# Six of eight experts on dispatched tokens, two on all tokens: a two-layer transformer on one core

## The chip, the core and the metric

The kernel runs on one core of a Trainium2 chip. The metric is the device time of one launch in microseconds (us). A core has a matrix engine (TensorE, "PE" in the profile), a vector engine (VectorE, "DVE"), an activation engine (ScalarE, "ACT"), a general processor (GpSimd, "POOL") and a queue engine (SyncE, "SP"). Each runs its own list of instructions in order, and they meet only at semaphores. SP and POOL also issue DMA transfers; a DMA counts 16 on its semaphore when its data has landed.

## The reference, cut to what matters

Two layers over 2048 tokens (2 x 1024) of width 128, each an attention part and a feed-forward part, with a residual and a layernorm after each part. The change lies in the first layer's feed-forward part, a mixture of eight experts. Each token goes to its two best experts, an expert takes 512 tokens at most, and what is over that is dropped:

```
E = 8; K = 2; N = 2048; capacity = K * N // E          # 512
topv, topi = top_k(softmax(xt @ wg), K)
topv = topv / sum(topv)
pos = ...                                              # place of the token in its expert's queue
valid = pos < capacity
gate = topv * valid
disp = zeros((E, capacity, M)).at[topi, pos].add(xk)   # 512 rows of 128 for each expert
h = relu(einsum('ecm,emh->ech', disp, w1) + b1)        # M = 128, H = 512
y = einsum('ech,ehm->ecm', h, w2) + b2
out = sum(gate[..., None] * y[topi, pos], axis=1)
```

What follows is `layernorm(x + out)`, an attention with 16 heads whose mask comes from a hash of the head's vectors, and a second feed-forward part with eight gated experts on all tokens.

## The kernel before

**Stages.** The first layer's recurrent part (`mixing`) lasts to about 114 us. The router (`route`) picks two experts per token. The mixture (`experts`, in `layer0_rest`) runs to 316 us. Then come one batch's attention (`attend`), the other batch's attention joined with the last feed-forward part, and that part's rest. Tokens stand in 4 chunks of 512; a chunk is 4 tiles of 128 tokens, one token on each partition.

**The dense mixture.** All eight experts are applied to all 2048 tokens, and a gate that is zero for unchosen experts weighs their outputs. There are `STEPS = NC * E` = 32 steps; step `q` is chunk `q // 8` with expert `q % 8`. Weights and tokens are held as two f16 parts each (`w0h`, `w0l`; `xh`, `xl`), and a product takes three matmuls. A step has four pieces:

- `hidden_tensor` (L924, PE): 12 matmuls of 512 columns into four PSUM banks.
- `hidden_scalar` (L962, L963, ACT): per bank one Relu to `h32` and one to `hh` (f16).
- `low_vector` (L980, DVE): `hl = h32 - hh`, four instructions.
- `out_tensor` (L937, PE): 48 matmuls of 128 columns; then `out_vector` (L989, DVE) adds gate times output to `moe`, four instructions.

PE's list is `hidden(q+1)`, then a slot `beside(q, 0)`, `out(q)`, `beside(q, 1)`. The slots carry the small work that leads to attention: for chunk c, whose steps end at `q = 8c + 7`, the layernorm (`pj.stats`, `pj.rsqrt` on POOL, `pj.norm`), the transposes (`turn_x`), the q and v projections (`qkv`, `take_qkv`) and the hash terms; then the first batch's hash scale and bits (`longest_heads`, `scales`, `bits_first`, `bits_last`, `lift`) and the rows for the first group of heads (`prepare`, `turn_sides`, `take_q`, `take_k`). All of it for the first batch (chunks 0 and 1) stands beside dense steps of chunks 1 to 3. Attention's first scores are L1970; its exponentials (L1789, 128x1024, ACT) set its pace.

**The router.** After the last logits DVE runs a chain of small instructions (L753 to L788): two best experts, running counts per expert from two matmuls (L816, L817), gates. `hidden(0)` and `hidden(1)` run on PE meanwhile; `hl` of step 0 stands behind the chain in DVE's list.

**Queues.** SP issues all transfers and has nothing to do between 112 us and the end of the mixture. POOL is nearly idle there. The order of each engine's list is written out by hand.

## Time and profile before

| | us |
|---|---|
| median of 3 runs | 829.74 (829.54 to 831.36) |
| the profiled execution, whole | 829.6 |
| its span from the first to the last instruction | 828.1 |
| to the router's first instruction | 114.4 |
| router, up to the first matmul of `out(0)` | 114.4 to 127.0 |
| mixture and the work beside it | 127.0 to 316.4 |
| first batch's attention | 316.4 to 465 |
| second batch's attention and last feed-forward part | 465 to 780 |
| rest | 780 to 828.1 |

Over the span PE is busy for 756.3 us, ACT for 606.9, DVE for 576.7 and POOL for 66.3. The page shows the granted clock of PE as a share of full speed. PE's busy time does not mean that it runs at its peak, since matmuls overlap; what a stage is worth is read from the start of one step to the start of the next.

### The profile page before, as it was taken

To read this page: it belongs to the slowest core of one execution; us is meant where nothing else is said; L and a number is where in the kernel's file an instruction comes from. 1 tells how busy PE (TensorE), PEld (TensorE's weight loads), DVE (VectorE), ACT (ScalarE), POOL (GpSimd) and SP (SyncE) were. 2 spreads that over 40 slices of the span, in tenths; PEclk is the share of its full clock that TensorE was granted. 3 is DMA by queue.
4 is the path that set the end of the run, shared out by engine and by line. 5 is a ranking of instruction groups with operands and counts; after the bars stand their busy time and mean duration, and the time that the engine had idled before them with its cause. 6 is when DMAs were issued, how large, how long until landed. Compare 5 with 4: busy or idle time off the path is not lost.

```text
span 828.1 us, 14772 instructions
## 1 busy us (share of the span) xinstructions
PE 756.3 (91%) x5339; PEld 376.7 (45%) x5339; DVE 576.7 (70%) x1215; ACT 606.9 (73%) x951; POOL 66.3 (8%) x79
## 2 busy tenths in 40 slices
PE   5698868999999888989986999999999999999996
PEld 2465637777776664323222233343333334444442
DVE  3999677687968975455563667666667678776775
ACT  5656447788888766999996878878878876556553
POOL 2534311000101001000000000000000000000000
PEclk9999979999999999999998999999999999999998
DMA  7200000000000002112110000000000000000000
...
DMA packets 18109, 14.52 MB, mean 18 GB/s; under 512 B 1093, under 2 KB 14840, under 8 KB 18040
## 3 DMA queue, kind: packets, MB, share of 16 engines
...
## 4 chain that ended last, share of the span: by engine, by line
PE 45%; issue 7%; ACT 6%; DVE 3%; POOLq 0%; POOL 0%; DVEq 0%; ACTq 0%
PE pb L2459 16%; PE pb L1976 10%; PE pb L2479 8%; ACT ex_scores L1789 6%; PE pb L1970 5%; PE pb L1518 2%; PE pb L1958 1%; DVE w1l L1834 1%; PE pb L1387 1%; DVE w1h L1832 0%; PE pb L2334 0%; DVE x L1828 0%; DVE fd_hl L2424 0%; DVE ex_scores L2412 0%; DVE ks L1429 0%
## 5 line engine op out<-in xcount | busy, mean ns | idle before, releaser
L1789 ACT ACTIVATE ex_scores<-pb 128x1024 f32<-128x1024 f32 x256 | 243.9, 1038 | 22.4 <-PE pb L1970 21.2
L1976 PE MATMUL pb<-ex_scores,va 128*32 128x512 f32 x1024 | 138.0, 612 | 0.0
L962 ACT ACTIVATE h<-pb,cols 128x512 f32<-128x512 f32 x128 | 89.6, 700 | 36.7 <-issue 17.4
L980 DVE TENSOR_TENSOR hl<-h,hh 128x512 f16<-128x512 f32 x128 | 87.4, 706 | 31.4 <-ACT hh L963 30.4
L2459 PE MATMUL pb<-xh,w1h 128*128 128x512 f16 x256 | 97.1, 379 | 0.7 <-DVE ex_scores L2412 0.5
L2459 PE MATMUL pb<-xh,w1l 128*128 128x512 f16 x256 | 97.0, 379 | 0.0
L2459 PE MATMUL pb<-xl,w1h 128*128 128x512 f16 x256 | 97.0, 379 | 0.0
L937 PE MATMUL pb<-w0h,hh 128*128 128x128 f16 x512 | 89.4, 222 | 2.2 <-DVE hl L980 2.2
L963 ACT ACTIVATE hh<-pb,cols 128x512 f16<-128x512 f32 x128 | 90.1, 704 | 0.0
L937 PE MATMUL pb<-w0l,hh 128*128 128x128 f16 x512 | 89.3, 221 | 0.0
L937 PE MATMUL pb<-w0h,hl 128*128 128x128 f16 x512 | 89.2, 221 | 0.0
L2424 DVE TENSOR_TENSOR fd_hl<-ex_scores,fd_hh 128x512 f16<-128x512 f32 x128 | 87.2, 681 | 0.1
L1970 PE MATMUL pb<-qT,kT 32*128 32x512 f32 x512 | 65.5, 501 | 18.9 <-ACT ex_scores L1789 12.5
L2412 DVE SCALAR_TENSOR_TENSOR ex_scores<-ex_scores,pb 128x512 f32<-128x512 f32 x61 | 41.9, 687 | 56.5 <-ACT ex_scores L2381 55.9
L2387 ACT ACTIVATE fd_hh<-ex_scores 128x512 f16<-128x512 f32 x128 | 79.7, 622 | 1.6 <-DVE ex_scores L2407 1.5
L2375 ACT ACTIVATE ex_scores<-pb 128x512 f32<-128x512 f32 x67 | 40.0, 597 | 51.9 <-PE pb L2459 51.9
L2407 DVE SCALAR_TENSOR_TENSOR ex_scores<-pb,ex_scores 128x512 f32<-128x512 f32 x67 | 46.3, 691 | 34.7 <-PE pb L2459 26.7
L2381 ACT ACTIVATE ex_scores<-pb 128x512 f32<-128x512 f32 x61 | 36.4, 597 | 42.1 <-PE pb L2459 42.1
L1970 PEld LDWEIGHTS pb<-qT,kT 32*128 32x128 f32 x512 | 24.8, 183 | 82.5 <-ACT ex_scores L1789 50.6
L937 PEld LDWEIGHTS pb<-w0h,hh 128*128 128x128 f16 x512 | 50.8, 99 | 5.5 <-DVE hl L980 2.7
L937 PEld LDWEIGHTS pb<-w0l,hh 128*128 128x128 f16 x512 | 50.9, 99 | 3.0
L937 PEld LDWEIGHTS pb<-w0h,hl 128*128 128x128 f16 x512 | 50.8, 99 | 0.0
...
## 6 DMA issues: line engine op xcount, KB each, us to landing
raw<-in_L_ffn_w_dram SPq DMA_DIRECT2D x16, 256.0 KB, 5.9
at_raw<-in_L_ffn_Wg_dram SPq DMA_DIRECT2D x8, 256.0 KB, 2.7
at_raw<-in_L_ffn_Wu_dram SPq DMA_DIRECT2D x8, 256.0 KB, 3.0
at_raw<-in_L_ffn_Wd_dram SPq DMA_DIRECT2D x8, 256.0 KB, 3.7
x<-in_L_attn_x_dram SPq DMA_DIRECT2D x4, 256.0 KB, 3.1
out_dram<-moe SPq DMA_DIRECT2D x4, 256.0 KB, 2.3
w_v<-in_L_attn_W_value_dram SPq DMA_DIRECT2D x1, 256.0 KB, 4.2
w_k<-in_L_attn_W_key_dram SPq DMA_DIRECT2D x1, 256.0 KB, 3.9
```

The costliest lines, as they stand in the source:

```text
L937: last = nc.tensor.matmul(out_bank(q)[:, tok], lhs[:, q % 2, k, tok], rhs[:, e, w2], start=(k == 0 and j == 0), stop=(k == HC - 1 and j == 2))
L962: nc.scalar.activation(h32[:, k, :], hid_bank(k), ACT.Relu, scale=1.0 / W_SCALE, bias=b1)
L963: nc.scalar.activation(hh[:, q % 2, k, :], hid_bank(k), ACT.Relu, scale=1.0 / W_SCALE, bias=b1).then_inc(hh_ready, 1)
L980: nc.vector.tensor_tensor(hl[:, q % 2, k, :], h32[:, k, :], hh[:, q % 2, k, :], ALU.subtract).then_inc(hl_ready, 1)
L1789: nc.scalar.activation(ex_of(u)[:, 2 * pair:2 * pair + 2, :], slot(n), ACT.Exp).then_inc(exp_done, 1)
L1970: nc.tensor.matmul(slot(u * PAIRS + pair)[:, i, :], kT[part, G % 2, kt * P:(kt + 1) * P], qT[part, G % 2, half * CH:(half + 1) * CH], star ...
L1976: last = nc.tensor.matmul(ps[h * AUG:(h + 1) * AUG, :], va[:, G % 2, kt, h, :], ex_of(u)[:, h, :], start=(kt == 0), stop=(kt == GT - 1))
L2387: nc.scalar.activation(hh[:, k, :], h32[:, k % 2, :], ACT.Copy).then_inc(hh_ready, 1)
L2407: nc.vector.scalar_tensor_tensor(out=h32[:, k % 2, :], in0=ps, scalar=1.0 / W_SCALE, in1=silu[:, k % 2, :], op0=ALU.mult, op1=ALU.mult).th ...
L2424: nc.vector.tensor_tensor(hl[:, k, :], h32[:, k % 2, :], hh[:, k, :], ALU.subtract).then_inc(hl_ready, 1)
L2459: last = nc.tensor.matmul(ps, lhs[:, bass.ds(e, 1), w], rhs[:, x], start=(i == 0), stop=(i == 2))
L2479: last = nc.tensor.matmul(sum_ps(c), w[:, bass.ds(e, 1), wd], h[:, k, :], start=False, stop=False, skip_group_check=True)
```

## The change

Experts 0 and 1 stay dense: 8 steps (4 chunks, 2 experts). For experts 2 to 7 the router also works out a row number for each of a token's two choices. POOL sends every token twice, by 32 indirect DMAs (128 rows of 512 bytes each, 64 KB), into a table `sent` in device memory with 512 places for each of the six experts; choices that are dense or dropped go to spare rows behind them. SP first fills the places with zeros (early in the kernel), and when all 32 have landed loads the table one expert at a time. Six sparse steps follow, one per expert, each with 512 rows. Ahead of its step a block is turned by four PE transposes (`turn_sent`), split by ACT (`high_sent`) and DVE (`low_sent`, two instructions). Its output is not added to `moe` but copied (one DVE instruction) and stored by SP in `returned`. When all six are stored POOL gathers both outputs of each token by 32 more indirect DMAs, eight for each chunk, and DVE adds them with their weights (`collect`). So a chunk's sum is complete only behind the last sparse step, and the work that stood in the slots beside dense steps now follows it. Chunks 2 and 3 are collected at the start of attention, whose `turn_x` and `qkv` for chunk 2 move two head steps (`kt`) later. A few semaphores of DVE are merged into one, with no change of order.

```diff
+DENSE = 2
+SPARSE = E - DENSE
+ROWS = SPARSE * CAP
...
+        sp.wait_ge(consts_ready, 1)
+        sp.dma_start(g.sent[0:ROWS, :].rearrange("(a p) c -> p a c", p=P),
+                     resting[:, :].rearrange("p (a c) -> p a c", a=1).broadcast_to([P, ROWS // P, C])).then_inc(w_in, 16)
...
+        for e in range(DENSE, E):
+            last = nc.vector.scalar_tensor_tensor(out=upto[:, e, :, :], in0=upto[:, e, :, :], scalar=float((e - DENSE) * CAP - 1),
+                                                  in1=keep[:, e, :, :], op0=ALU.add, op1=ALU.mult)
+        nc.vector.tensor_reduce(kept, keep[:, DENSE:E, :, :].rearrange("p e k t -> p k t e"), AX.X, ALU.add)
+        link(last)
+        link(nc.vector.tensor_reduce(place, upto[:, DENSE:E, :, :].rearrange("p e k t -> p k t e"), AX.X, ALU.add))
+        link(nc.vector.scalar_tensor_tensor(out=left, in0=kept, scalar=1.0, in1=spare[:, :, :], op0=ALU.subtract, op1=ALU.mult))
+        nc.vector.tensor_tensor(to_row, place, left, ALU.subtract).then_inc(routed, 1)
+        nc.vector.tensor_copy(from_row, place).then_inc(routed, 1)
...
+    def scatter(pool):
+
+        pool.wait_ge(routed, ROWS_BACK)
+        for t in range(NT):
+            for k in range(TOPK):
+                nc.gpsimd.indirect_dma_start(
+                    out=g.sent[:, :], out_offset=bass.IndirectOffsetOnAxis(ap=to_row[:, k, t:t + 1], axis=0),
+                    in_=g.x0[:, t, :], in_offset=None).then_inc(scattered, 16)
+
+    def gather(pool, c, tiles):
+        for i in tiles:
+            for k in range(TOPK):
+                t = c * TPC + i
+                nc.gpsimd.indirect_dma_start(
+                    out=g.collected[c][:, i, k, :], out_offset=None, in_=g.returned[:, :],
+                    in_offset=bass.IndirectOffsetOnAxis(ap=from_row[:, k, t:t + 1], axis=0)).then_inc(g.collected_in[c % 2], 16)
...
+    STEPS = FULL + SPARSE
+    expert = lambda q: q % DENSE if q < FULL else q - FULL + DENSE
...
+    def sync(sp):
+        sp.wait_ge(ro.scattered, 16 * NT * TOPK)
+        for j in range(SPARSE):
+            sp.dma_start(cm.dispatched[j], g.sent[j * CAP:(j + 1) * CAP, :].rearrange("(t p) c -> p t c", p=P)).then_inc(sent_in, 16)
+            sp.wait_ge(sent_in, 16 * (j + 1))
+        for j in range(SPARSE):
+            sp.wait_ge(out_used, FULL + j + 1)
+            sp.dma_start(g.returned[j * CAP:(j + 1) * CAP, :].rearrange("(t p) c -> p t c", p=P),
+                         cm.expert_out[j % 2].rearrange("p (t c) -> p t c", t=TPC)).then_inc(returned_in[j % 2], 16)
+
+    def turn_sent(pe, j):
+        pe.wait_ge(sent_in, 16 * (j + 1))
+        if j >= 2:
+            pe.wait_ge(sent_l_ready, j - 1)
+        for i in range(TPC):
+            last = nc.tensor.transpose(sent_bank(j)[:, i * P:(i + 1) * P], cm.dispatched[j][:, i, :], g.ident[:, :])
+        last.then_inc(sent_turned, 1)
+
+    def high_sent(act, j):
+        act.wait_ge(sent_turned, j + 1)
+        nc.scalar.activation(sent_h(j), sent_bank(j), ACT.Copy).then_inc(sent_h_ready, 1)
+
+    def low_sent(dve, j):
+        dve.wait_ge(sent_h_ready, j + 1)
+        chain(dve, g.dve_step, g.dve_steps)(nc.vector.tensor_copy(sent_T(j), sent_bank(j)))
+        nc.vector.tensor_tensor(sent_l(j), sent_T(j), sent_h(j), ALU.subtract).then_inc(sent_l_ready, 1)
...
+        if q >= FULL:
+            return sent_h(q - FULL), sent_l(q - FULL)
+        cols = slice(q // DENSE * CH, (q // DENSE + 1) * CH)
+        return g.xh[:, cols], g.xl[:, cols]
+
     def hidden_tensor(pe, q):
-        c, e = q // E, q % E
-        x = slice(c * CH, (c + 1) * CH)
-        if c == 0:
+        e = expert(q)
+        xh, xl = tokens_of(q)
+        if q >= FULL:
+            pe.wait_ge(sent_l_ready, q - FULL + 1)
...
                 hidden_tensor(pe, q + 1)
             beside(pe, q, 0)
+            if FULL <= q + 2 < STEPS:
+                turn_sent(pe, q + 2 - FULL)
             out_tensor(pe, q)
...
+            if FULL <= q + 2 < STEPS:
+                high_sent(act, q + 2 - FULL)
...
+        if q >= FULL:
+            j = q - FULL
+            if j >= 2:
+                dve.wait_ge(returned_in[j % 2], 16 * (j // 2))
+            nc.vector.tensor_scalar(cm.expert_out[j % 2], out_bank(q), 1.0 / W_SCALE, None, ALU.mult).then_inc(out_used, 1)
+            return
+        c, e = q // DENSE, expert(q)
...
+            if FULL <= q + 2 < STEPS:
+                low_sent(dve, q + 2 - FULL)
...
             pj.consts(pool, cm)
+            ro.scatter(pool)
             pr.clear(pool)
+            for i in range(2):
+                pool.wait_ge(ex.returned_in[i], 16 * SPARSE // 2)
+            ro.gather(pool, 0, range(TPC))
+            ro.gather(pool, 1, range(2))
             pj.rsqrt(pool, 0)
+            ro.gather(pool, 1, range(2, TPC))
             pj.hash_terms(pool, 0)
+            ro.gather(pool, 2, range(2))
             pj.rsqrt(pool, 1)
+            ro.gather(pool, 2, range(2, TPC))
             pj.hash_terms(pool, 1)
             pj.hash_root(pool, 0)
-            pj.rsqrt(pool, 2)
+            ro.gather(pool, 3, range(TPC))
...
+            ex.scalar(act, ro.beside_scalar)
+            pj.take_x(act, 0, pb[:, 6, :])
+            pj.take_x(act, 1, pb[:, 1, :])
...
             ex.vector(dve, beside)
+            pj.collect(dve, 0)
+            pj.stats(dve, 0)
+            pj.norm(dve, 0)
+            pj.take_qkv(dve, 0, 0, pb[:, 7, :])
+            pj.take_qkv(dve, 0, 1, pb[:, 0, :])
+            pj.collect(dve, 1)
+            pj.stats(dve, 1)
+            pj.reduce_terms(dve, 0)
+            pj.norm(dve, 1)
+            pj.take_qkv(dve, 1, 0, pb[:, 2, :])
+            pj.take_qkv(dve, 1, 1, pb[:, 3, :])
+            pj.reduce_terms(dve, 1)
+            pj.longest_tokens(dve, 0)
+            pj.longest_heads(dve, 0, pb[:, 7, :])
+            pj.scales(dve, 0)
+            pj.take_scales(dve, 0, pb[:, 7, :])
+            pj.bits_first(dve, 0)
+            pj.bits_last(dve, 0)
+            pj.lift(dve, 0, pb[:, 7, :])
+            pr.prepare(dve, 0)
+            for half in range(T // CH):
+                pr.take_q(dve, 0, half, pb[:, 2 * half, :])
+                pr.take_k(dve, 0, half, pb[:, 2 * half + 1, :])
...
             ex.tensor(pe, beside)
+            pj.turn_x(pe, 0, pb[:, 6, :])
+            pj.qkv(pe, 0, 0, pb[:, 7, :])
+            pj.qkv(pe, 0, 1, pb[:, 0, :])
+            pj.turn_x(pe, 1, pb[:, 1, :])
+            pj.qkv(pe, 1, 0, pb[:, 2, :])
+            pj.qkv(pe, 1, 1, pb[:, 3, :])
+            pj.turn_longest(pe, 0, pb[:, 7, :])
+            pj.spread_scales(pe, 0, pb[:, 7, :])
+            pj.counts(pe, 0, pb[:, 7, :])
+            pe.wait_ge(pj.qkv_used, 4)
+            for half in range(T // CH):
+                pr.turn_sides(pe, 0, half, pb[:, 2 * half, :], pb[:, 2 * half + 1, :])
...
+    def collect(dve, c):
+        dve.wait_ge(g.collected_in[c % 2], 16 * TPC * TOPK * (c // 2 + 1))
+        for k in range(TOPK):
+            for i in range(TPC):
+                t = c * TPC + i
+                last = nc.vector.scalar_tensor_tensor(
+                    out=g.moe[:, t, :], in0=g.collected[c][:, i, k, :], scalar=g.gate_down[:, TOPK + k, t:t + 1],
+                    in1=g.moe[:, t, :], op0=ALU.mult, op1=ALU.add)
+            link(dve)(last)
...
+                pj.collect(dve, 2)
+                pj.stats(dve, 2)
+                pj.collect(dve, 3)
+                pj.norm(dve, 2)
...```

POOL, from the constants of the projection on. The kernel before: `qs`, `ks` and `va` are cleared, then the two small operations of each chunk's layernorm and hash follow (`pj_rs`, `ctx`).

```order
L1232 MEMSET pj_half 16x1
L1467 MEMSET qs 128x1024
L1468 MEMSET ks 128x1024
L1469 MEMSET va 128x2048
L1471 MEMSET qs 128x32
L1472 MEMSET ks 128x32
L1473 MEMSET ks 128x32x2
L1474 MEMSET va 128x64
L1237 TENSOR_TENSOR pj_rs<-pj_vare,minus_half 128x4
L1242 TENSOR_TENSOR ctx<-q,pj_bcast 128x4x128
```

The changed kernel, from the same place: `sent_rows<-x,rest` are the indirect DMAs that send, `hT<-returned_rows` those that gather chunks 0 and 1.

```order
L1317 MEMSET pj_half 16x1
L879 DMA sent_rows<-x,rest 7168x128 x32
L1560 MEMSET qs 128x1024
L1561 MEMSET ks 128x1024
L1562 MEMSET va 128x2048
L1564 MEMSET qs 128x32
L1565 MEMSET ks 128x32
L1566 MEMSET ks 128x32x2
L1567 MEMSET va 128x64
L887 DMA hT<-returned_rows,gate_down 128x128 x12
L1322 TENSOR_TENSOR pj_rs<-pj_vare,minus_half 128x4
L887 DMA hT<-returned_rows,gate_down 128x128 x4
```

The 32 sends stand ahead of the clears, and the 12 first gathers ahead of the first `pj_rs`.

DVE, around the end of chunk 0's last step. The kernel before: `pj_stats` to `pj_vare` and `x<-moe` are the chunk's layernorm, `hl` and `moe<-pb` belong to dense steps.

```order
L980 TENSOR_TENSOR hl<-h,hh 128x512 x4
L989 SCALAR_TENSOR_TENSOR moe<-pb,gate_down,moe 128x128 x4
L1260 BN_STATS pj_stats<-moe 128x6 x4
L1263 BN_AGGR pj_mv<-pj_stats 128x2 x4
L1265 TENSOR_SCALAR pj_vare<-pj_mv 128x4
L980 TENSOR_TENSOR hl<-h,hh 128x512 x4
L989 SCALAR_TENSOR_TENSOR moe<-pb,gate_down,moe 128x128 x4
L1271 TENSOR_SCALAR x<-moe,pj_mv,pj_rs 128x128 x4
L980 TENSOR_TENSOR hl<-h,hh 128x512 x4
L989 SCALAR_TENSOR_TENSOR moe<-pb,gate_down,moe 128x128 x4
```

The changed kernel, from the last sparse block's preparation (`xT`) to the same layernorm; `w_k<-pb` and `w_v<-pb` are the copies of sparse outputs.

```order
L1076 TENSOR_TENSOR hl<-h,hh 128x512 x4
L991 COPY xT<-pb 128x512
L992 TENSOR_TENSOR xT<-xT 128x512
L1084 TENSOR_SCALAR w_v<-pb 128x512
L1076 TENSOR_TENSOR hl<-h,hh 128x512 x4
L1084 TENSOR_SCALAR w_k<-pb 128x512
L1084 TENSOR_SCALAR w_v<-pb 128x512
L1348 SCALAR_TENSOR_TENSOR moe<-hT,gate_down,moe 128x128 x8
L1355 BN_STATS pj_stats<-moe 128x6 x4
L1358 BN_AGGR pj_mv<-pj_stats 128x2 x4
L1360 TENSOR_SCALAR pj_vare<-pj_mv 128x4
```

The layernorm stood between dense steps, and now stands behind the last sparse output and the eight additions of `collect`.

## Rows read from the trace of the kernel before

**Rows 1.** Busy time by stretch: length, busy us (instructions) per engine, PE clock, DMA.

```profile
164.25:316.42 152.17, 144.12 (x1597) 106.59 (x1594) 123.57 (x319) 119.61 (x203) 8.24 (x6) 0.99 0.01 2
```

**Rows 2.** PE by time: start us, us, engine, line, operands; [idle before <- releaser].

```profile
164.25 0.38 PE L924 MATMUL pb<-xh,w0h 128*128 128x512 f16 x1
...
169.52 0.38 PE L924 MATMUL pb<-xh,w0h 128*128 128x512 f16 x1
...
172.11 0.22 PE L937 MATMUL pb<-w0h,hh 128*128 128x128 f16 x1
...
316.42 0.51 PE L1970 MATMUL pb<-qT,kT 32*128 32x512 f32 x4 [1.65 <-PEq L1013]
```

**Rows 3.** ACT and DVE by time, in the same dense step.

```profile
170.42 0.69 ACT L962 ACTIVATE h<-pb,cols 128x512 f32<-128x512 f32 x1 [0.54 <-issue]
...
174.42 0.73 ACT L963 ACTIVATE hh<-pb,cols 128x512 f16<-128x512 f32 x1
175.18 0.69 DVE L980 TENSOR_TENSOR hl<-h,hh 128x512 f16<-128x512 f32 x1 [0.46 <-ACT hh L963]
175.79 1.12 DVE L989 SCALAR_TENSOR_TENSOR moe<-pb,gate_down,moe 128x128 f32<-128x128 f32 x4
```

**Rows 4.** DVE by time, in the router's chain.

```profile
118.22 0.18 DVE L764 TENSOR_TENSOR gap<-top 128x16 f32<-128x16 f32 x1
...
122.12 0.43 DVE L774 SCALAR_TENSOR_TENSOR keep<-upto,onehot 128x256 f32<-128x256 f32 x1
...
124.40 3.93 DVE L980 TENSOR_TENSOR hl<-h,hh 128x512 f16<-128x512 f32 x6
```

**Rows 5.** DMA issues: size of one, median us from issue to landing.

```profile
x<-in_L_attn_x_dram SPq DMA_DIRECT2D x4, 256.0 KB, 3.1
out_dram<-moe SPq DMA_DIRECT2D x4, 256.0 KB, 2.3
z<-in_L_attn_W_key_dram SPq DMA_DIRECT2D x1, 64.0 KB, 2.5
```

**Rows 6.** SP's queue by time: one DMA issue, and how long it holds the queue.

```profile
2.02 0.25 SPq L206 DMA_DIRECT2D rows<-n_L_attn_time_decay_dram  x1
```

**Rows 7.** POOL by time, and DVE beside one of its products.

```profile
178.52 1.39 POOL L1237 TENSOR_TENSOR pj_rs<-pj_vare,minus_half 128x4 f32<-128x4 f32 x1 [32.27 <-DVE pj_vare L1265]
206.36 1.77 POOL L1242 TENSOR_TENSOR ctx<-q,pj_bcast 128x512 f32<-128x512 f32 x1 [26.45 <-DVE v L1288]
...
317.84 1.01 POOL L1237 TENSOR_TENSOR pj_rs<-pj_vare,minus_half 128x4 f32<-128x4 f32 x1 [46.98 <-DVE pj_vare L1265]
...
206.31 3.58 DVE L980 TENSOR_TENSOR hl<-h,hh 128x512 f16<-128x512 f32 x4
```

**Rows 8.** Busy time in DVE's stretches of one chunk's statistics, norm, and projection take.

```profile
176.94:178.45 1.51, 1.51 (x23) 1.26 (x22) 1.44 (x10) 1.51 (x4) 0.00 (x0) 1.00 0.05 11
182.10:183.22 1.12, 1.12 (x15) 0.77 (x14) 1.10 (x5) 1.12 (x3) 0.00 (x0) 1.00 0.00 0
242.81:243.70 0.89, 0.89 (x6) 0.39 (x4) 0.88 (x5) 0.32 (x1) 0.00 (x0) 1.00 0.00 0
```

**Rows 9.** Busy time in DVE's six stretches, hash terms to prepared rows: first, sum.

```profile
255.23:257.60 2.37, 0.55 (x3) 0.06 (x1) 2.30 (x6) 2.37 (x5) 0.00 (x0) 1.00 0.00 0
...
sum 11.81, PE 6.68 PEld 2.99 DVE 10.88 ACT 11.81 POOL 0.00; mean PE 1.11 PEld 0.50 DVE 1.81 ACT 1.97 POOL 0.00
```

**Rows 10.** PE and ACT by time: four transposes, one projection pair, one PSUM copy.

```profile
110.39 1.11 PE L795 MATMUL pb<-ident,x 128*128 128x128 f32 x4 [4.59 <-DVE x L490]
...
321.77 2.08 PE L1387 MATMUL pb<-pj_w_T,x 128*128 128x256 f32 x4
327.02 1.13 PE L1387 MATMUL pb<-pj_w_T,x 128*128 128x256 f32 x4
...
320.59 0.63 ACT L1253 ACTIVATE x<-pb 128x512 f32<-128x512 f32 x1
```

**Rows 11.** ACT by time at attention's start.

```profile
324.51 3.77 ACT L1789 ACTIVATE ex_scores<-pb 128x1024 f32<-128x1024 f32 x4 [1.46 <-PE pb L1970]
```

203 lines of the change are left out of this document (82 added, 121 removed).

## The prediction, made before the changed kernel ran

> **What bounds the kernel now.** I read the busy time by stretch, then PE by time inside one dense step, then the other engines in the same step. In the mixture PE is busy for 144 of 152 us at full clock [rows 1], more than DVE or ACT. A step is 5.27 us from one `hidden` to the next: 2.59 of `hidden`, 2.68 of `out` [rows 2]. ACT and DVE run beside it: ACT's first Relu of a step starts 0.90 us after `hidden` does, its last ends at 5.63, DVE's fourth `hl` ends at 6.35 [rows 2, 3]. So PE sets the pace, and ACT and DVE have slack only because PE is always one step ahead. The work in the slots is hidden; whatever is moved out of them is paid in full.
>
> **What goes.** 32 steps become 14. Eighteen steps at 5.27 us are 95 us of PE time. The rest of the sum is what comes back, so I follow the new program by time, on the clock of the profiled execution (829.6 us whole), up to attention's first scores, which were at 316.4 [rows 2].
>
> **1. The router.** Ahead of `gate` DVE gets six small products, two sums over experts, and three small instructions; one more stands behind it. The nearest small instruction is 0.18 us, one on 256 elements 0.43 [rows 4]. Six at about 0.12 back to back, two at 0.38 and four at 0.2 with their waits come to 2.1 us. `hl` of step 0 stands behind that in DVE's list and PE waits for it, so this is on the path; row numbers are ready at 122.6 + 1.8 = 124.4. The twelve instructions can't cost less than nothing or more than 12 x 0.43 = 5 us.
>
> **2. The sends.** This is the term that decides, and the trace has no indirect DMA and none issued by POOL. Call its time on POOL c. From below: SP's queue issues a DMA in 0.25 us [rows 6]. From above: if one had to land before the next starts, a 64 KB transfer takes 2.5 us [rows 5]. Between them, since POOL's own processor must work out 128 addresses, the nearest rows are POOL's shortest vector operations with real work, 1.01 and 1.39 us for four elements a partition [rows 7]. I take their mean, c = 1.2. Then 32 sends end at 124.4 + 38.4 = 162.8, the last lands 2.5 later, and SP's first load takes 3.1 [rows 5]: block 0 is there at 168.4. What hides this is the eight dense steps. `hidden(7)` started at 164.25 [rows 2] and moves by step 1 to 166.35; the first `turn_sent` stands right behind it, at 169.0. So there are 0.6 us to spare, and the sends are hidden up to c = 1.22; beyond that each 0.1 costs 3.2 us. The later loads, one after another at some 3.5 us, are ahead of steps twice as long. The clears of `qs`, `ks`, `va` wait behind the sends on POOL and are wanted only 100 us later. The zero fill is 1.5 MB in a stretch in which nothing waits for DMA, and the places are needed 90 us later: nothing.
>
> The Trainium skill, DMA: Bandwidth & Descriptors, section Latency and other measured facts, gives about 1 us as the first-byte latency of a DMA issued by GpSimd; with c = 1.0 the sum below would be 2.4 us less.
>
> **3. Sparse steps.** The preparation is not free: `hidden(q+1)` now waits for `low_sent`, which stands in DVE's list behind the fourth `hl` of the step before, and on ACT behind that step's eighth Relu. From the start of a `hidden`: ACT's last Relu ends at 5.63, `high_sent` takes about 0.6, the two DVE instructions 0.69 each, handovers 0.1 [rows 3, 10]: 7.7 us to the next `hidden`, where PE alone would need 5.27 and four transposes, 0.7 (1.11 at half clock [rows 10]). Six iterations at 7.7 put `hidden(13)` at 166.35 + 46.2 = 212.6. Its last `hl` is 6.35 later, `out(13)` takes 2.7: 221.7. The copy, 0.8, SP's issue and the store, 2.7 [rows 5]: POOL may gather from 225.3.
>
> **4. The way back.** Chunk 0 takes eight gathers and a landing, 8c + 2.5 = 12.1: 237.4. From there, in us behind that point, with PE at half clock since it has been idle (transposes 1.11, a projection pair 2.08 instead of 1.13 [rows 10]): `collect`, twice 1.12 [rows 3]; statistics 1.5, POOL's power 1.4, norm 1.1 [rows 7, 8]: 6.4. Transposes, ACT copy 0.63, projection, take 0.89: 11.1; the second pair 13.2. Then two lists run side by side. DVE: `collect(1)`, 2.25 and 1 for the product of POOL beside it, statistics 1.5, and it is at 18.0. POOL: the product 1.8, four gathers 4.8 that stand ahead of `rsqrt(1)`, the power 1.4: 21.2, and POOL is later. Norm, transposes, copy, two projections and takes: 29.1. The six stretches from the hash terms to `prepare` are 11.8 [rows 9], 1.0 for POOL's second product, 2.1 for the matmuls and the root between them: 44.0. Four sets of transposes and a last copy, 5.1: 49.1. Some 25 handovers at 0.08 and the end of the block, 0.5: 51.6. First scores at 237.4 + 51.6 = 289.0, against 316.4: **27.4 us earlier**. Of the gathers twelve lie on this path, so c counts 12 times here; the others lie beside it.
>
> **5. Attention's start.** DVE now begins with two `collect`, the statistics and norm of chunk 2: 4.5 + 1.5 + 1.1 = 7.1 us. PE's slot for `turn_x(2)` came to 5.4 us after the first scores (the place of L1387 at 321.8 [rows 2, 10]), so PE waits 1.7 there; ACT idled for 1.46 at that same place before [rows 11], for the projection that now comes later. I take 1.0 us net. Behind it everything is as before.
>
> **Sum.** 829.6 - 27.4 + 1.0 = **803.2**. The profiled execution is 0.1 us under the median, which I leave out.
>
> **The rivals.**
>
> A. *The sends are longer than their cover, because they meet DVE.* The trace shows the two engines in each other's way: beside POOL's product of 1.77 us four `hl` take 3.58 instead of 4 x 0.69 at most [rows 3, 7]. If each send had to wait out one `hl` (0.69), c would be 1.9 during the dense steps: 32 x (1.9 - 1.22) = 22 us, 825. Against it: a send reads one number a partition, and the gathers run when DVE mostly waits. On this stands the Trainium skill, SBUF — State Buffer, sections SBUF: two separate sides and Who interferes with whom: descriptors of a GpSimd DMA can't be written while DVE runs a two-port copy, and 620 ns become 3100. The page names `tensor_copy` and `tensor_scalar` as the culprits, and says of `tensor_tensor` that it takes only the read interface. By it the `hl` wouldn't hold the writes, and the few two-port copies beside the sends would; at 3.1 us each the sends would end 60 us late and the kernel be slower. No run here shows either yet. Chance 0.14.
>
> B. *Slower: POOL has one DMA under way at a time.* Each send and gather then costs its whole trip, 2.5 us. The sends pass their cover by 32 x (2.5 - 1.22) = 41 us, PE stands still in front of the first `turn_sent`, and the way back grows by 12 x 1.3 = 16: 860. It decides from 32(c - 1.22) + 12(c - 1.2) = 26.4, c = 1.8. For it: that no row shows POOL's queue. Against it: SP issues several in a row without waiting for any. Chance 0.17, with all other cases above c = 1.8.
>
> C. *Sparse steps are bound by PE after all*, if `low_sent` slips ahead or the loads come early: 6.0 instead of 7.7 us, six times, 10 us less: 793. Against it: the lists are fixed. Chance 0.07.
>
> D. *The change doesn't shorten the stage as said*: the path behind the last step is half as long again (25 us), since none of its some 25 handovers has cover: 828, no difference. Chance 0.06.
>
> **How the numbers follow.** The forecast, c from 0.9 to 1.35 and the path within 5 us, has chance 0.56 and gives about 798 to 812. For the low end c = 0.25: seven to eight gathers' worth on the path, 8 to 11 us, 792. The high end takes in A and D and stops short of B: 832. Faster by over 0.2% (1.7 us, about what a measurement of this kernel can tell from no change): the forecast, C, most of A and some of D, 0.80; within: 0.03; slower: B, 0.17.
>
> **What would show it.** In the changed profile: DMA issues of POOL about 1.2 us apart, the last of 32 near 163; `hidden(7)` near 166 and no gap in front of the first `turn_sent`; sparse `hidden` 7.7 us apart; POOL's first gather near 225; first scores near 289. A gap of PE near 169 means c is over 1.22. A first gather on time with late scores means that step 4 is too short, and gathers over 1.2 us apart while DVE waits mean that c is not DVE's doing. The forecast is wrong if either the sends or the path behind the last store takes 25 us more.

## The result, and the profile after

The changed kernel took **806.43 us** (median of three runs, 803.24 to 808.26) where the kernel before took 829.74: a ratio of 0.971 (95% interval 0.966 to 0.976). The profiled execution is the longest of the three, 808.26 us.

The page of the kernel after, its busy times (PEld is PE's loading of weights) and its strips of 40 slices (20.2 us each; each digit is tenths):

```profile
span 806.5 us, 12388 instructions
PE 677.3 (84%) x4283; PEld 315.1 (39%) x4283; DVE 529.6 (66%) x1109; ACT 525.2 (65%) x813; POOL 127.5 (16%) x145
PE   5797867987712369989886999999999999999996
PEclk9889979999975559999996999999999999999999
POOL 2623216740046510000000000000000000000000
```

PE lost 79 us of work against the page before (756.3 to 677.3), but the span lost only 21.6. The hole is in the strips: in slices 12 to 14 (222 to 282 us) PE does one to three tenths of a slice, at half clock from the 13th, while POOL works. That is the way back from the experts to attention, which before lay in the slots beside dense steps.

The router. DVE's rows (start us, us, line, operation, output and input; in brackets the idle time before, and what ended it), answering to [rows 4]:

```profile
121.91 0.42 DVE L790 SCALAR_TENSOR_TENSOR keep<-upto,onehot 128x256 f32<-128x256 f32 x1
122.37 0.70 DVE L793 SCALAR_TENSOR_TENSOR upto<-upto,keep 128x32 f32<-128x32 f32 x6
122.99 0.47 DVE L795 TENSOR_REDUCE logit<-keep 128x32 f32<-128x192 f32 x1
...
124.21 0.17 DVE L800 CAST gate_down<-logit 128x32 uint32<-128x32 f32 x1
...
126.29 1.29 DVE L1076 TENSOR_TENSOR hl<-h,hh 128x512 f16<-128x512 f32 x2
```

From `keep` to the first `hl` it is 4.38 us; before it was 122.12 to 124.40, 2.28. The router costs 2.10 us more.

The sends (POOL), the block loads (SP's queue), the first transposes of a block (PE) and the Relus around them (ACT), answering to [rows 2, 3, 5]:

```profile
125.64 1.28 POOL L879 DMA_INDIRECT sent_rows<-x,rest  x1 [14.27 <-issue]
127.22 1.19 POOL L879 DMA_INDIRECT sent_rows<-x,rest  x1 [0.30 <-issue]
128.72 1.50 POOL L879 DMA_INDIRECT sent_rows<-x,rest  x1 [0.30 <-issue]
130.53 0.96 POOL L879 DMA_INDIRECT sent_rows<-x,rest  x1 [0.30 <-issue]
...
167.53 0.96 POOL L879 DMA_INDIRECT sent_rows<-x,rest  x1 [0.30 <-issue]
```

```profile
169.77 3.01 SPq L970 DMA_DIRECT2D hx<-sent_rows  x2
```

```profile
172.51 1.08 PE L982 MATMUL pb<-ident,hx 128*128 128x128 f32 x4 [3.58 <-DMA hx<-sent_rows]
```

```profile
167.07 0.69 ACT L1056 ACTIVATE h<-pb,cols 128x512 f32<-128x512 f32 x1 [0.54 <-issue]
...
178.18 0.69 ACT L1056 ACTIVATE h<-pb,cols 128x512 f32<-128x512 f32 x1 [3.96 <-PE pb L1016]
...
185.92 0.69 ACT L1056 ACTIVATE h<-pb,cols 128x512 f32<-128x512 f32 x1 [2.53 <-issue]
```

A send holds POOL for 0.96 us and the next starts 0.30 later: 1.26 each. Eight of the 32 took 1.08 to 1.50, together 2.7 us over that, and the train lasted from 125.64 to 168.49. PE stood still for 3.58 us in front of the first `turn_sent`. The first Relu of step 8 came 11.11 us after that of step 7; from there the steps are 7.75 apart.

The way back: the first gather (POOL), the first `collect` (DVE), the first scores and the first piece of attention that waits (PE), answering to [rows 2, 7, 10]:

```profile
229.09 0.99 POOL L887 DMA_INDIRECT hT<-returned_rows,gate_down  x1 [56.53 <-DMA returned_rows<-w_v]
230.39 0.95 POOL L887 DMA_INDIRECT hT<-returned_rows,gate_down  x1 [0.30 <-issue]
```

```profile
240.43 2.31 DVE L1348 SCALAR_TENSOR_TENSOR moe<-hT,gate_down,moe 128x128 f32<-128x128 f32 x8 [14.42 <-DMA hT<-returned_rows,gate_down]
```

```profile
289.77 0.50 PE L2065 MATMUL pb<-qT,kT 32*128 32x512 f32 x4 [1.21 <-PEq L1118]
...
293.95 1.94 PE L2071 MATMUL pb<-ex_scores,va 128*32 128x512 f32 x8
296.97 1.09 PE L1473 MATMUL pb<-ident,x 128*128 128x128 f32 x4 [1.09 <-DVE x L1366]
```

First scores come 26.65 us earlier than at 316.42 [rows 2], but the execution ends only 21.3 us earlier. So 5.3 us are given back behind them, at two places. To find them I compare the sixteen places where attention turns an output (L1958 before, L2053 after), which are the same work in both: from first scores to the first of them it is 24.40 us before and 27.42 after (+3.0); from the eighth to the ninth, where the second batch begins, 32.56 and 34.81 (+2.25). The first, eighth and ninth of them, in before and in after:

```profile
340.82 0.66 PE L1958 MATMUL pb<-ident,x 128*128 128x128 f32 x4
...
446.03 0.66 PE L1958 MATMUL pb<-ident,x 128*128 128x128 f32 x4 [0.82 <-DVE x L1828]
...
478.59 0.66 PE L1958 MATMUL pb<-ident,x 128*128 128x128 f32 x4
```

```profile
317.19 0.65 PE L2053 MATMUL pb<-ident,x 128*128 128x128 f32 x4
...
422.42 0.66 PE L2053 MATMUL pb<-ident,x 128*128 128x128 f32 x4 [0.82 <-DVE x L1920]
...
457.23 0.66 PE L2053 MATMUL pb<-ident,x 128*128 128x128 f32 x4
```

Between the first and the eighth, and from the ninth to the end, the two agree within 0.25 us. At both places PE is at half clock, and for longer than before. The windows (length, busy us of PE, PEld, DVE, ACT and POOL with instructions, PE clock, DMA share, GB/s), first of after, then of before:

```profile
292.00:302.00 10.00, 7.70 (x36) 2.20 (x40) 7.22 (x34) 7.00 (x9) 2.07 (x2) 0.50 0.39 126
425.50:438.40 12.90, 9.14 (x42) 2.22 (x43) 3.23 (x14) 7.75 (x8) 1.03 (x1) 0.50 0.01 4
```

```profile
320.50:324.00 3.50, 3.50 (x16) 1.40 (x8) 0.04 (x1) 2.55 (x4) 0.00 (x0) 0.54 0.54 187
450.70:457.10 6.40, 4.33 (x24) 0.98 (x24) 3.00 (x14) 4.57 (x5) 1.03 (x1) 0.50 0.00 1
```

### The profile page after: what moved, and what is told of

Its sections match the earlier page's. It is cut to its first block, busy times and chain, and to the rows that moved or that the text cites. A ratio compares the mean times of both kernels' runs of the same rounds, so it can differ in the third digit from the quotient of the medians.

```text
span 806.5 us, 12388 instructions
## 1 busy us (share of the span) xinstructions
PE 677.3 (84%) x4283; PEld 315.1 (39%) x4283; DVE 529.6 (66%) x1109; ACT 525.2 (65%) x813; POOL 127.5 (16%) x145
## 2 busy tenths in 40 slices
PE   5797867987712369989886999999999999999996
POOL 2623216740046510000000000000000000000000
## 4 chain that ended last, share of the span: by engine, by line
PE 47%; issue 7%; ACT 6%; DVE 4%; POOLq 0%; POOL 0%; DVEq 0%; ACTq 0%
PE pb L2552 17%; PE pb L2071 11%; PE pb L2572 9%; PE pb L2065 5%; ACT ex_scores L1881 5%; PE pb L1611 2%; PE pb L2053 1%; DVE w1l L1925 1%; DVE moe L1348 1%; PE pb L1482 1%; DVE w1h L1924 0%; PE pb L2427 0%; DVE x L1920 0%; PE pb L1473 0%; DVE fd_hl L2517 0%
## 5 line engine op out<-in xcount | busy, mean ns | idle before, releaser
L2071 PE MATMUL pb<-ex_scores,va 128*32 128x512 f32 x1024 | 141.0, 624 | 0.0
L2065 PE MATMUL pb<-qT,kT 32*128 32x512 f32 x512 | 66.9, 512 | 18.2 <-ACT ex_scores L1881 11.9
L2500 DVE SCALAR_TENSOR_TENSOR ex_scores<-pb,ex_scores 128x512 f32<-128x512 f32 x67 | 46.3, 691 | 34.7 <-PE pb L2552 27.3
L2065 PEld LDWEIGHTS pb<-qT,kT 32*128 32x128 f32 x512 | 25.3, 187 | 82.5 <-ACT ex_scores L1881 50.1
L1056 ACT ACTIVATE h<-pb,cols 128x512 f32<-128x512 f32 x56 | 39.2, 700 | 28.0 <-issue 16.4
L1076 DVE TENSOR_TENSOR hl<-h,hh 128x512 f16<-128x512 f32 x56 | 38.3, 692 | 28.3 <-ACT hh L1057 28.0
L2572 PE MATMUL pb<-fd_hh,w1h 128*128 128x512 f16 x128 | 48.9, 382 | 0.1
L2572 PE MATMUL pb<-fd_hl,w1h 128*128 128x512 f16 x128 | 48.5, 379 | 0.0
L2572 PE MATMUL pb<-fd_hh,w1l 128*128 128x512 f16 x128 | 48.5, 379 | 0.0
L2510 DVE SCALAR_TENSOR_TENSOR ex_scores<-pb,ex_scores 128x512 f32<-128x512 f32 x61 | 42.2, 692 | 5.9 <-DVE ex_scores L2505 0.4
L1029 PE MATMUL pb<-w0h,hh 128*128 128x128 f16 x224 | 40.7, 226 | 3.3 <-DVE hl L1076 3.3
L2449 POOL TENSOR_TENSOR fd_rs<-fd_vare,minus_half 128x4 f32<-128x4 f32 x4 | 4.1, 1014 | 236.7 <-DVE fd_vare L2413 236.7
L1029 PE MATMUL pb<-w0l,hh 128*128 128x128 f16 x224 | 40.6, 226 | 0.0
## 6 DMA issues: line engine op xcount, KB each, us to landing
raw<-in_L_ffn_w_dram SPq DMA_DIRECT2D x16, 256.0 KB, 5.9
at_raw<-in_L_ffn_Wg_dram SPq DMA_DIRECT2D x8, 256.0 KB, 2.7
at_raw<-in_L_ffn_Wu_dram SPq DMA_DIRECT2D x8, 256.0 KB, 3.2
at_raw<-in_L_ffn_Wd_dram SPq DMA_DIRECT2D x8, 256.0 KB, 3.8
x<-in_L_attn_x_dram SPq DMA_DIRECT2D x4, 256.0 KB, 3.2
out_dram<-moe SPq DMA_DIRECT2D x4, 256.0 KB, 2.3
returned_rows<-w_k SPq DMA_DIRECT2D x3, 256.0 KB, 2.3
```

The lines of the kernel that those rows point to most:

```text
L1029: last = nc.tensor.matmul(out_bank(q)[:, tok], lhs[:, q % 2, k, tok], rhs[:, e, w2], start=(k == 0 and j == 0), stop=(k == HC - 1 and j == 2))
L2065: nc.tensor.matmul(slot(u * PAIRS + pair)[:, i, :], kT[part, G % 2, kt * P:(kt + 1) * P], qT[part, G % 2, half * CH:(half + 1) * CH], star ...
L2071: last = nc.tensor.matmul(ps[h * AUG:(h + 1) * AUG, :], va[:, G % 2, kt, h, :], ex_of(u)[:, h, :], start=(kt == 0), stop=(kt == GT - 1))
L2500: nc.vector.scalar_tensor_tensor(out=h32[:, k % 2, :], in0=ps, scalar=1.0 / W_SCALE, in1=silu[:, k % 2, :], op0=ALU.mult, op1=ALU.mult).th ...
L2510: nc.vector.scalar_tensor_tensor(out=h32[:, k % 2, :], in0=up_ps, scalar=0.5 / W_SCALE ** 2, in1=silu[:, k % 2, :], op0=ALU.mult, op1=ALU. ...
L2572: last = nc.tensor.matmul(sum_ps(c), w[:, bass.ds(e, 1), wd], h[:, k, :], start=False, stop=False, skip_group_check=True)
```

## The experiments

Two executions of one kernel differ by up to 8 us in the whole (`warm`, 799.64 to 807.76), so I read most verdicts from places inside the trace. All times in this table are differences between starts of rows: the first `hl` of step 0, the first gather, the first `collect`, the first scores, the first turned output, and the eighth and ninth turned output. The last column is the ratio of the times to those of the kernel before on the same chip; its median was 826.0 to 829.7 from one set of runs to another, so kernels are compared by ratios and not by their medians.

| kernel | first `hl` at | `hl` to gather | gather to collect | collect to scores | scores to 1st out | 8th to 9th out | ratio (95%) |
|---|---|---|---|---|---|---|---|
| before | 124.40 | | | | 24.40 | 32.56 | |
| before_again | 122.04 | | | | 24.45 | 33.15 | 1.001 (0.998 to 1.003) |
| after | 126.29 | 102.80 | 11.34 | 49.34 | 27.42 | 34.81 | 0.971 (0.966 to 0.976) |
| again | 121.98 | 101.32 | 11.34 | 49.33 | 27.99 | 33.31 | 0.972 (0.969 to 0.975) |
| half_sends | 126.04 | 100.07 | 11.33 | 49.17 | 27.70 | 34.82 | 0.974 (0.970 to 0.978) |
| dense3 | 123.21 | 112.71 | 11.46 | 49.05 | 27.82 | 33.22 | 0.985 (0.981 to 0.990) |
| ahead | 126.41 | 92.59 | 11.35 | 49.33 | 27.41 | 34.78 | 0.960 (0.957 to 0.964) |
| late0 | 123.36 | 90.74 | 11.34 | 49.34 | 27.49 | 34.80 | 0.960 (0.956 to 0.965) |
| half_gathers | 122.13 | 101.44 | 6.39 | 46.11 | 25.28 | 33.79 | 0.957 (0.953 to 0.961) |
| warm | 122.06 | 102.88 | 11.39 | 48.17 | 27.99 | 33.37 | 0.970 (0.965 to 0.975) |
| order_collect | 126.02 | 102.86 | 11.32 | 49.34 | 25.31 | 33.08 | 0.969 (0.965 to 0.972) |
| combo | 123.45 | 92.74 | 11.43 | 46.31 | 25.10 | 32.99 | 0.955 (0.951 to 0.959) |
| combo2 | 125.96 | 91.41 | 11.37 | 44.45 | 25.05 | 32.97 | 0.948 (0.945 to 0.951) |

**Chance or not: the two kernels once more.**

> The changed kernel once more, nothing edited. Its profiled execution (808.3 us) gained 26.65 us up to the first scores but 21.3 at the end. Theory 1 (chance in the clock): the 5.3 us are lost in two stretches at half clock, 292 to 302 and 425.5 to 438.4, whose length differs from execution to execution; then this run's profile shows other lengths there, the times spread over about 803 to 808, and the landmarks before 292 agree within 0.5 us. Theory 2 (fixed): the same two stretches have the same lengths again, and the median is 806 to 808. Theory 1 is the likelier, since the three times of the first run spread over 5 us.

> The kernel before, unedited, for a second profile. The stretch from the eighth to the ninth turned output of the attention, where the joint stage begins and TensorE falls to half clock, took 32.56 us in the profile of before and 33.0 to 34.8 in nine profiles of changed kernels. Theory (chance): it lies somewhere between 32.5 and 34.8 here too, and the start of the first expert step differs by up to 4 us from 124.4. Rival (the change lengthens it): 32.56 again, within 0.1.

Theory 2 is right for the first place; the second stays open. The stretch from the eighth to the ninth output took 33.31 us in the second profile of the changed kernel and 33.15 in the second of before, so it differs by 1.5 us between executions of one kernel, and 32.56 is not before's fixed value. But chance alone is not shown: of the thirteen values the two of before and the three of kernels with the edit of `order_collect` (below) are the five lowest, 32.56 to 33.15, and the other eight are 33.22 to 34.82. The length goes with the half clock there, which lasted 6.8 us in the five, 10.2 where the stretch took 33.2 to 33.8, and 13.7 where it took 34.8. What sets that is not shown, so a part of the 2.25 us may be the change's. The stretch behind the first scores is not chance: 24.40 and 24.45 before, 27.4 to 28.0 in all seven profiles that leave its order as the change made it and gather everything. My expectation that the places ahead of it agree within 0.5 us was wrong: the first `hl` lies between 121.98 and 126.41 in the changed kernels and at 124.40 and 122.04 in the kernel before, so the stages ahead of the router, to which the change adds only the zero fill, spread the times of one kernel by some 4 us. A further 1.5 us is in the stall ahead of step 8, which this execution hardly had (ACT and PE of `again`):

```profile
164.24 0.69 ACT L1056 ACTIVATE h<-pb,cols 128x512 f32<-128x512 f32 x1 [0.53 <-issue]
...
172.33 0.69 ACT L1056 ACTIVATE h<-pb,cols 128x512 f32<-128x512 f32 x1 [2.78 <-PE pb L1016]
```

```profile
168.29 0.63 PE L982 MATMUL pb<-ident,hx 128*128 128x128 f32 x4 [2.20 <-DMA hx<-sent_rows]
```

Step 8 follows step 7 by 8.09 us, not 11.11. Half of the difference is no gain: its dense steps had been 1.5 us slower against the sends (step 1, from its first Relu to that of step 2, took 9.73 us instead of 8.26), so PE waited for 2.20 us instead of 3.58. The other half is the clock. Behind 2.20 us it held (four transposes in 0.63), and the first Relu of step 8 came 4.04 us behind the start of the transposes; behind 3.58 it fell (1.08), the output layer behind them ran at half clock too, and the Relu came 5.67 us behind.

**The sends.** `half_sends` leaves out the sends of each token's second expert:

```
-            for k in range(TOPK):
+            for k in range(1):
...
-        sp.wait_ge(ro.scattered, 16 * NT * TOPK)
+        sp.wait_ge(ro.scattered, 16 * NT)
```

> Only the 16 sends of each token's first expert are issued, the 16 of its second expert are left out, so their tokens are missing from the dispatched rows; all gathers stay. Theory: the train of 32 sends at about 1.34 us ends 3.4 us too late for the first sparse step (first ReLU of step 8 at 178.18 where a pitch of 7.74 after 167.07 gives 174.81); with 16 sends the train ends near 147 and that stall goes: step 8's first ReLU 3.4 us earlier (+-0.4), the whole 3.4 us shorter than the changed kernel, 803 of 806.4 in the median. Rival: the first sparse step waits for its own load, transposes and split, not for the sends; then nothing moves (0 to 0.5 us). Second rival: the sends also slow the dense steps beside them; then the dense pitch falls below 5.27 and more than 3.4 us come back.

```profile
167.43 0.69 ACT L1056 ACTIVATE h<-pb,cols 128x512 f32<-128x512 f32 x1 [0.54 <-issue]
...
172.00 0.65 ACT L987 ACTIVATE xT<-pb 128x512 f16<-128x512 f32 x1
175.18 0.69 ACT L1056 ACTIVATE h<-pb,cols 128x512 f32<-128x512 f32 x1 [2.53 <-issue]
```

With half the sends step 8 follows step 7 by 7.75 us like every sparse step: the stall of 3.36 was the sends'. The dense pitch is 5.27 here with no send beside it (162.16 to 167.43) and 5.27 in after with them, so sends don't slow these steps. The whole time did not show it (0.974 beside 0.972 for `again`): 3 us drown in where the router happens to start (first `hl` at 126.04 against 121.98) and in the stretch from the eighth to the ninth output. Against the first `hl` the gather came 2.73 us earlier than in after and 1.25 earlier than in `again`.

**More experts dense.** `dense3` changes `DENSE = 2` to 3 (and the two waits for stores, since five blocks don't split evenly). In it the gates of the third dense expert share their place in `gate_down` with those of the collected rows, so that expert's outputs get wrong gates; the instructions are the full ones.

> Three experts on all tokens (12 dense steps) and five on dispatched tokens; the sends stay 32. Theory, by the prices of the trace: 4 dense steps more (4 x 5.27 = 21.1), the stall ahead of the first sparse step gone since the sends end long before (0.3 to 3.4 less), one sparse step fewer (7.75 less): 10 to 13 us slower than the changed kernel; from the first remainder of VectorE to the first gather 102.8 or 101.3 becomes about 112.7. Rival: the dense steps beside the sends are what the sends slow, so later dense steps are cheaper and the loss is under 8 us.

From first `hl` to first gather it took 112.71 us, +9.91 on after and +11.39 on `again`, and the ratio, 0.985, lies 0.014 above theirs (some 12 us). Against after the prices add: 21.08 - 7.75 - 3.36 = 9.97. Against `again`, whose stall was 0.34, they give 12.99; 1.3 of the 1.6 us between is step 1, which took 9.73 us in `again` and 8.43 here.

**The sparse steps.** `ahead` puts the preparation of block j in front of the hidden layer of step j - 1, in all three lists; PE's edit:

```
+            if FULL < q + 2 < STEPS:
+                turn_sent(pe, q + 2 - FULL)
             if q < STEPS - 1:
                 hidden_tensor(pe, q + 1)
             beside(pe, q, 0)
-            if FULL <= q + 2 < STEPS:
-                turn_sent(pe, q + 2 - FULL)
+            if q + 2 == FULL:
+                turn_sent(pe, 0)
```

> The transposes and the split of block j are put ahead of the hidden layer of step j-1 on TensorE, ScalarE and VectorE, instead of behind it (block 0 stays where it was). Theory: a sparse step's 7.74 us are one loop: hidden layer, eight ReLUs of ScalarE (4.6), the high half of the next block (0.65), its low half on VectorE (1.4), the next hidden layer; with the split a step ahead the loop opens, and the pitch falls to TensorE's own work of a step, about 5.8 to 6.0 us. Five pitches, so 9 us less (8 to 10): 797 us. Rival: the pitch is set by something else that repeats (stores, loads of 2.9 us, ScalarE's and VectorE's order), and stays above 7.4: less than 2 us. Third possibility: block 1 is not there when step 8 wants it, which takes 1 to 3 us of the gain back.

```profile
189.42 0.60 ACT L987 ACTIVATE xT<-pb 128x512 f16<-128x512 f32 x1 [0.29 <-PE pb L982]
190.11 0.69 ACT L1058 ACTIVATE h<-pb,cols 128x512 f32<-128x512 f32 x1
...
195.13 0.60 ACT L987 ACTIVATE xT<-pb 128x512 f16<-128x512 f32 x1 [0.29 <-PE pb L982]
195.83 0.69 ACT L1058 ACTIVATE h<-pb,cols 128x512 f32<-128x512 f32 x1
```

The pitch fell from 7.75 to 5.72 us, and the first gather came 10.2 us earlier against the first `hl`. The loop was the limit, as said. Of the third possibility 0.4 us shows: step 8's first Relu came 52.27 us behind the first `hl`, not 51.89.

`late0` is `ahead` with the transposes of block 0 behind `out(6)` and two loads under way at once:

```
             beside(pe, q, 0)
-            if q + 2 == FULL:
-                turn_sent(pe, 0)
             out_tensor(pe, q)
+            if q + 2 == FULL:
+                turn_sent(pe, 0)
```

> The kernel `ahead`, with the transposes of block 0 put behind the output layer of step 6 instead of in front of it, and two block loads under way at a time instead of one. Theory: in `ahead` TensorE stood 3.5 us at those transposes with 2.7 us of output layer ready behind them, ran that layer at half clock afterwards, and the transposes of block 1 waited for a load that was issued only when block 0 had landed; now the output layer fills the wait. First ReLU of step 8 comes 2 to 3 us earlier against the first send (52.9 in `ahead`, 50 to 51 here); 2 to 3 us off the whole. Rival: the wait only moves (block 0 lands when it lands, and step 8 needs its split): under 0.7 us.

Neither: step 8's first Relu came 51.08 us behind the first send, 1.85 earlier than in `ahead`; in `combo` and `combo2`, which hold the same edit, 0.85 and 1.19 earlier, and in `combo` the gather gained nothing (92.74). The ratio did not move either (0.960 both). The way from the transposes to that Relu did get shorter, 4.1 to 4.4 us in the three instead of 6.12; but the transposes started no earlier, 46.9 to 47.7 us behind the first send where it was 46.8. So a part of the wait only moved, and the rest of the theory is not shown by the whole.

**The gathers.** `half_gathers` leaves out the gathers and the sums of each token's second expert (the loop in `collect` is cut in the same way):

```
-            for k in range(TOPK):
+            for k in range(1):
                 t = c * TPC + i
                 nc.gpsimd.indirect_dma_start(
```

> Only the gathers and the collecting of each token's first expert are done, so the outputs of its second expert (of experts 2 to 7) are left out. Theory: gathers stand on the path, 1.25 us each: 4 fewer ahead of the first collect (5.0 us from first gather to first collect: 11.3 becomes 6.3), a collect of 4 operations instead of 8 (1.16 less), and the second collect no longer beside the hash product (3.48 becomes about 1.16); so first gather to first scores falls from 60.7 to 52.2 (8.5 less), and the stretch behind the first scores by 1 to 2 more. Rival: transfers, not issues, set the first collect; then gather-to-collect falls by under 2 us and only VectorE's 3.5 us go.

```profile
229.96 1.14 DVE L1348 SCALAR_TENSOR_TENSOR moe<-hT,gate_down,moe 128x128 f32<-128x128 f32 x4 [9.47 <-DMA hT<-returned_rows,gate_down]
```

Gather to collect fell by 4.95 us, four issues at 1.25 (5.0 expected), and first gather to first scores by 8.18 (8.5 expected). The issues of POOL set the path, not the transfers. Two of the four issues between POOL's product and `rsqrt(1)` went too, and that piece fell from 6.39 us to 3.87. Behind the first scores another 2.1 us went, which leads to the next.

**The start of attention.** `order_collect` splits `collect(3)` around the norm of chunk 2:

```
-                pj.collect(dve, 3)
+                pj.collect(dve, 3, range(1))
                 pj.norm(dve, 2)
+                pj.collect(dve, 3, range(1, TOPK))
```

> At the attention's start VectorE collects only the first half of chunk 3 ahead of the normalisation of chunk 2, and the second half behind it. Theory: TensorE's turn of chunk 2 waits 1.09 us for that normalisation, which comes 1.16 us earlier; the scores behind it come about 1.1 us earlier: 805.3 of 806.4. Rival: the stretch is at half clock and TensorE-bound, and the 1.1 us are given back at once (0 to 0.3 us). The spread of the changed kernel (5 us) may hide either in the times, so the verdict goes by the positions of the landmarks in the trace.

```profile
293.71 1.94 PE L2072 MATMUL pb<-ex_scores,va 128*32 128x512 f32 x8
295.75 1.09 PE L1473 MATMUL pb<-ident,x 128*128 128x128 f32 x4
296.77 0.80 PE L2066 MATMUL pb<-qT,kT 32*128 32x512 f32 x4
297.50 1.54 PE L2072 MATMUL pb<-ex_scores,va 128*32 128x512 f32 x8
```

PE no longer waits for `turn_x(2)`, and the stretch fell from 27.42 to 25.31: 2.1 us, twice the wait. The other half I put down to the clock, which was back in 7 us instead of 10 (the second and third values in 1.54 and 1.07, where they took 1.94 and 1.50 in after). So 2.1 of the 3.0 us that attention's start gave back were DVE's order; the 0.9 left to the kernel before (24.40) was not followed.

**Is it the clock on the way back?** `warm` gives PE 150 matmuls that nobody reads, in front of its six waits, 75, 35, 10, 4, 12 and 14 by this function:

```
+            def warm(n):
+                for i in range(n):
+                    nc.tensor.matmul(pb[:, 4 + i % 2, :], g.w0h[:, 0, 0:P], g.w0h[:, 0, 0:CH], start=True, stop=True)
```

> TensorE is given 150 matmuls whose results nobody reads (75, 35, 10, 4, 12 and 14 of them ahead of its six waits between the last sparse step and the first scores; each 0.22 us at the full clock, 0.43 at half), nothing else. Theory: the granted clock was 0.50 almost all the way from 236 to 288 and TensorE's small pieces on the way back take 1.6 to 1.7 times as long (turn of a chunk 1.09 against 0.66, two projections 3.78 against 2.1 for eight matmuls, four turns of the sides 4.27 against 2.6); at the full clock collect-to-first-scores falls from 49.3 to about 44 us, and the stretch from first scores to the first turned output from 27.4 to about 25.5. Together 5 to 7 us. Rival: VectorE and GpSimd set the way back, TensorE's pieces lie beside them: under 2 us. Second rival: the extra matmuls end later than what TensorE waits for, and the stretch grows.

The theory fell by its size. Collect to scores gave 1.2 us (49.34 to 48.17), and the stretch behind nothing (27.99). DVE's and POOL's last pieces and the first of attention show why:

```profile
281.55 0.68 DVE L1618 CAST kT<-pb 128x512 fp32r<-128x512 f32 x1
284.35 1.79 DVE L1359 SCALAR_TENSOR_TENSOR moe<-xh,gate_down,moe 128x128 f32<-128x128 f32 x6 [2.12 <-PEq L1118]
```

```profile
277.78 0.99 POOL L887 DMA_INDIRECT xl<-returned_rows,gate_down  x1 [0.31 <-issue]
```

```profile
284.50 0.79 PE L2076 MATMUL pb<-qT,kT 32*128 32x512 f32 x4 [3.48 <-PEq L1118]
```

DVE was done at 282.23, but no engine entered attention before 284.3: 5.5 us behind the end of POOL's last gather (278.77). In after this bound lay at 283.94 + 5.5 = 289.4, and DVE was done at 289.29: two paths of equal length. DVE's path from the first `collect` to its end got 3.0 us shorter (48.86 to 45.90), and 1.2 of them came through. PE then stood for 3.48 us and was at half clock again when attention began.

`combo2` is `late0`, `order_collect` and `warm` (which together are `combo`), with two of the last eight gathers put into a gap of POOL, and with other counts of the idle-time matmuls (90, 38, 10, 4, 10 and 14):

```
             pj.hash_terms(pool, 1)
+            ro.gather(pool, 3, range(1))
             pj.hash_root(pool, 0)
-            ro.gather(pool, 3, range(TPC))
+            ro.gather(pool, 3, range(1, TPC))
```

> `late0`, `order_collect` and `warm` in one. Theory: the three act in stretches that follow one another (step 8 to first collect; collect to scores; the attention's start), so their gains add, except that `warm` and `order_collect` share the half-clock stretch behind the first scores: 9.7 (ahead) + 2.5 + 5.5 + 2 = about 20 us under the changed kernel, 782 to 787 where that is 802 to 806. Rival: the gains overlap, because GpSimd's 32 gathers (40 us) set the way back once TensorE is faster there: 790 or more.

> `combo` with two of the eight gathers of the last chunk put ahead of GpSimd's root, into a gap where it idled 2.39 us, and 90, 38, 10, 4, 10 and 14 idle-time matmuls. Theory: in `combo` and `warm` all engines left the stage together 5.5 us behind the end of GpSimd's last gather (278.77 to 284.31 in `warm`), while VectorE had been done 2.1 us before; with that gather 2.5 us earlier VectorE is last again and the first scores come 1.8 to 2.1 us earlier (collect to first scores 46.3 becomes 44.4). Rival: the stage's end is not tied to the gathers, and nothing moves (under 0.3 us).

`combo` went to 789.4 us, short of the 782 to 787 expected: its collect to scores is 46.31, held by POOL as in `warm` (DVE idled 1.79 us in front of attention), and its first gather is no earlier than in `ahead`. `combo2` took 1.86 us off collect to scores, as expected: 1.47 of DVE's idle time in front of attention, which is the gathers', and 0.40 of DVE's own path. DVE is last again:

```profile
265.44 0.95 POOL L887 DMA_INDIRECT xl<-returned_rows,gate_down  x1 [0.30 <-issue]
```

```profile
272.03 0.68 DVE L1626 CAST kT<-pb 128x512 fp32r<-128x512 f32 x1
273.03 2.31 DVE L1367 SCALAR_TENSOR_TENSOR moe<-xh,gate_down,moe 128x128 f32<-128x128 f32 x8 [0.32 <-PEq L1125]
```

At **786.2 us** (784.5 to 787.5) it is the fastest version, 5.2% under the kernel before and, by the ratios, some 19 us under the changed one.

## Why the prediction was right

It said 803.2 us, faster, with 792 and 832 as the ends; the median was 806.4. The mechanism held, and that the total is so near is in part luck: two errors of 3 to 4 us ahead of the first scores cancel.

**What bounds, and what goes.** Right: the dense pitch stayed at 5.27 us, and eighteen steps fewer is the gain from which all else is taken.

**1. The router.** Right: 2.10 us against 2.1. But the first send left at 125.64, 1.2 us after the row numbers were written (124.4), not at once: a delay that the sum did not have.

**2. The sends**, the term that decided. c was 1.26 us, 1.34 on average with the eight slow ones; 1.2 was taken. The break-even was put at 1.22 with "a gap of PE near 169 means c is over 1.22": the gap is there, 3.58 us ahead of 172.51. 32 x 0.14 = 4.5 and the late start of 1.2, less the 0.6 to spare and 1.6 from a landing and load that took 4.0 instead of 5.6, make the 3.5 us by which `turn_sent` came late (172.51 against 169.0). Most of the 1.6 is a landing charged behind the last issue, though it runs from that issue's start. This was the mis-sized term, and `half_sends` shows that it is the sends alone. That a wait of 3.58 us also brings PE to half clock, which is 1.6 of the 3.4 us that step 8 lost, was not foreseen.

**3. Sparse steps.** Right in price and cause: 7.75 us against 7.7, and `ahead` shows that `low_sent` behind the Relus is what makes it. First gather at 229.09 against 225.3, 3.8 late: 3.2 of it is the stall (step 8's first Relu at 178.18, where the sum puts 174.95), and 0.6 lies behind.

**4. The way back.** Too long by 3.0 us, which hid the stall: gathers and landing 11.3 against 12.1, collect to scores 49.3 against 51.6. The first excess is again a landing charged behind the last issue. The second is the 2.0 us for 25 handovers: the pieces without them come to 49.1, and DVE's last one ended 48.86 behind the first `collect`. PE was at half clock almost throughout, as assumed. "c counts 12 times" is borne out by `half_gathers` for the six issues that it takes off the path: 4.95 and 2.52 us, 1.245 each. What the step missed is a second path of the same length: POOL's 32 gathers and the 5.5 us from its last one to the next stage. First scores at 289.77 against 289.0 is thus two errors of 3 to 4 us that cancel by luck.

**5. Attention's start.** Cause right (PE waits for `turn_x(2)`, 1.09 us), size wrong: 3.0 us against 1.0. `order_collect` takes 2.1 of them back by the order alone, the wait and what I put down to the half clock around it. Behind it "everything is as before" holds for the work, but the second batch's start took 0.2 to 2.3 us longer in after and `again` than in the two profiles of before, and whether that is chance is open.

**Sum.** 829.6 - 26.65 + 3.0 + 2.25 = 808.2, the profiled execution. In `again` the stall and the second batch's start give less, and the median was 801.6, on a chip where the kernel before took 826.0: the ratio is the same, 0.972.

**Rivals.** A, sends that meet DVE: the mechanism is there and costs 2.7 us, not 22, for eight sends of 32. Apart from the first send, each slow one began while DVE ran an `hl` or the split of a weight (L81), and ended 0.83 us behind the end of that instruction, as here (152.71 + 0.69 + 0.83 = 154.23):

```profile
152.71 0.69 DVE L1076 TENSOR_TENSOR hl<-h,hh 128x512 f16<-128x512 f32 x1 [0.45 <-ACT hh L1057]
```

```profile
152.80 1.43 POOL L879 DMA_INDIRECT sent_rows<-x,rest  x1 [0.31 <-issue]
```

A send that began before an `hl` did, in its last 0.05 us, or while DVE ran `moe<-pb`, took 0.96. So a send waits out the rest of one `hl` at most, and only if it begins inside one; the rival charged a whole one to each. The rule of the Trainium skill (SBUF — State Buffer, Who interferes with whom) on two-port copies was not put to the test: DVE ran no larger copy beside the sends but L1373 (at 168.22, from PSUM), when the last send was under way. B, one DMA at a time: false, a send starts 0.30 us after the end of the one before, while a landing takes 2.6. C: not so here, but `ahead` makes it so, 5.72 us a step where 6.0 was named, and 10 us less as said. D: false.

The first-byte latency of about 1 us that the Trainium skill gives (DMA: Bandwidth & Descriptors, Latency and other measured facts) is neither of the prices that mattered here: 1.26 us of POOL's time for an issue, 2.6 to the landing.
